# An attention stage with its turning of q and k on VectorE, and its last products in f32r passes

### What does this kernel compute?

```python
x = _rmsnorm(tokens, norm_w)
q = x @ Wq
k, v = jnp.split(x @ Wkv, 2, axis=-1)
q, k, v = (split(q), split(k), split(v))          # (b, heads, n, 64)
q = _head_rmsnorm(q, q_gamma)                     # unit norm, times (gamma + 1) * 8
k = _head_rmsnorm(k, k_gamma)
sim = jnp.einsum('bhid,bhjd->bhij', q, k)
sim = jnp.tanh(sim / SOFTCLAMP) * SOFTCLAMP
attn = jax.nn.softmax(sim * DIM_HEAD ** (-0.5), axis=-1)
out = jnp.einsum('bhij,bhjd->bhid', attn, v)
return out.transpose(0, 2, 1, 3).reshape(b, n, HEADS * DIM_HEAD) @ Wo
```

### What was edited?

VectorE turns q and k with its own transpose, which turns blocks of 32x32. The loads bring the blocks to where they then lie right: each of four transfers per pair fills 32 partitions of q and k in runs of 32 numbers (128 bytes), where one transfer per pair brought runs of 1,536 bytes. The values come by a transfer of their own. Both are loaded two pairs ahead, into two buffers instead of four, and q, k and v lie in three planes in DRAM. VectorE's order in a pair is: turn q, the use of the earlier slot, keep the values' result, turn k, the use of this slot. The reciprocals are kept as a high and a low part in two rows that one f32r pass adds while it spreads them. The product with Wo is made in three f32r passes of high and low parts, for which VectorE splits each quotient (two operations more per pair) and, once at the start, Wo. The bank of px is doubled and the uses are dealt out over the slots anew.

```diff
...
-                            sp.dma_start(qkv_dram[bass.ds(n, 1), :, t * P:(t + 1) * P, a, :].rearrange("n q p d -> p (n q) d"),
+                            sp.dma_start(qkv_dram[bass.ds(n, 1), :, a, t * P:(t + 1) * P, :].rearrange("n q p d -> p (n q) d"),
...
-        wo = s.sb("wo", [P, PAIRS, D])
+        wo, wo_lo = s.sb("wo", [P, PAIRS, D], F32R), s.sb("wo_lo", [P, PAIRS, D], F32R)
         gamma = s.sb("gamma", [P, 2, PAIRS])
         scale = s.sb("scale", [P, PAIRS])
-        qkv = s.sb("qkv", [P, 4, GT, 3, P])
+        qk = s.sb("qk", [P, 2, 2, SEQ])
+        vs = s.sb("vs", [P, 2, GT, P])
...
-        o = s.sb("o", [P, PAIRS, SEQ])
-        rec = s.sb("rec", [P, SEQ])
+        o, o_lo = s.sb("o", [P, PAIRS, SEQ], F32R), s.sb("o_lo", [P, PAIRS, SEQ], F32R)
+        wo_raw = raw[:, 0:PAIRS // 2].rearrange("p a n -> p (a n)").rearrange("p (q d) -> p q d", q=PAIRS)
+        rec, rec_both = s.sb("rec", [P, SEQ]), s.sb("rec_both", [P, SEQ], F32R)
         column = s.sb("column", [P, 2, 32])
...
-        spread = s.sb("spread", [P, 4, 2, DH])
-        turned = s.ps("turned", [P, 2, SEQ])
+        second = s.sb("second", [P, 1])
+        spread = s.sb("spread", [P, 4, 2, DH], F32R)
         pS = s.ps("pS", [P, 2, 2, SEQ])
+        flat = s.ps("flat", [P, SEQ])
         pO = s.ps("pO", [P, SEQ])
-        px = s.ps("px", [P, SEQ])
-        landed = s.sem("landed")
-        qkv_landed = s.sems("qkv_landed", 4)
+        px = s.ps("px", [P, 2, SEQ])
...
+        later = [((0, 0), "spread", 0), ((0, 1), "spread", 1), ((1, 0), "spread", 2), ((1, 1), "spread", 3),
+                 ((2, 0), "sums", 1), ((3, 0), "spread", 4), ((3, 1), "spread", 5), ((4, 0), "spread", 6), ((4, 1), "spread", 7),
+                 ((5, 0), "out", 0), ((5, 1), "out", 1), ((6, 0), "out", 2), ((6, 1), "out", 3)]
+        own = [((7, 0), "sums", 0)]
...
+                def load_qk(n, p):
+                    for c in range(4):
+                        rows = slice(32 * c, 32 * c + 32)
+                        sp.dma_start(qk[rows, p % 2].rearrange("i a (b j) -> i (a b) j", j=32),
+                                     qkv_dram[bass.ds(n, 1), p, 0:2, :, rows].rearrange("n a (b i) j -> i (n a b) j", i=32)
+                                     ).then_inc(qk_landed[p % 2], 16)
+                def load_v(n, p):
+                    sp.dma_start(vs[:, p % 2], qkv_dram[bass.ds(n, 1), p, 2].rearrange("n (t p) d -> p (n t) d", p=P)
+                                 ).then_inc(v_landed[p % 2], 16)
...
+                            coming = (n, p + 2) if p < PAIRS - 2 else (n + 1, p + 2 - PAIRS)
+                            wait_at(sp, k_turned, m + 1, ready)
+                            load_qk(*coming)
                             wait_at(sp, pv_ready, m + 3, ready)
-                            load(*((n, p + 4) if p < 4 else (n + 1, p - 4)))
-                        if p == 5 and not (isinstance(n, int) and n == 0):
-                            wait_at(sp, px_free, USES * n + 1, ready)
+                            load_v(*coming)
...
+                def turn_q(n, p):
                     v, m = p % 2, PAIRS * n + p
+                    wait_at(dve, qk_landed[p % 2], 256 * n + (64 * (p // 2) + 64), ready)
+                    if not (isinstance(n, int) and m == 0):
+                        wait_at(dve, k_free, m, ready)
+                    if not (isinstance(n, int) and m < 2):
+                        wait_at(dve, score_ready, GT * m - GT, ready)
+                    dve.transpose(flat[:], qk[:, p % 2, 0, :]).then_inc(q_turned, 1)
...
-                    dve.tensor_scalar(qT[:, v, :], turned[:, 0, :], scale[:, p:p + 1], None, ALU.mult).then_inc(hi_ready, 1)
-                    wait_at(dve, k_turned, m + 1, ready)
-                    dve.tensor_copy(kT[:, v, :], turned[:, 1, :]).then_inc(hi_ready, 1)
+                    dve.tensor_scalar(qT[:, v, :], flat[:], scale[:, p:p + 1], None, ALU.mult).then_inc(hi_ready, 1)
...
+                def turn_k(n, p):
+                    v, m = p % 2, PAIRS * n + p
+                    wait_at(dve, q_free, m + 1, ready)
+                    dve.transpose(flat[:], qk[:, p % 2, 1, :]).then_inc(k_turned, 1)
+                    wait_at(dve, k_turned, m + 1, ready)
+                    dve.tensor_copy(kT[:, v, :], flat[:]).then_inc(hi_ready, 1)
                     wait_at(dve, hi_ready, 2 * m + 2, ready)
-                    dve.tensor_tensor(kT_lo[:, v, :], turned[:, 1, :], kT[:, v, :].bitcast(F32), ALU.subtract
+                    dve.tensor_tensor(kT_lo[:, v, :], flat[:], kT[:, v, :].bitcast(F32), ALU.subtract
...
+                        dve.tensor_copy(rec_both[:], rec[:]).then_inc(rec_rounded, 1)
+                        wait_at(dve, rec_rounded, 2 * n + which + 1, ready)
+                        dve.scalar_tensor_tensor(out=rec_both[:], in0=rec_both[:].bitcast(F32), scalar=second[:, 0:1],
+                                                 in1=rec[:], op0=ALU.mult, op1=ALU.add).then_inc(rec_ready, 1)
...
-                        dve.tensor_tensor(o[:, which, :], raw[:, which, :], px[:], ALU.mult).then_inc(px_free, 1)
+                        m1 = PAIRS * n + which + 1
+                        dve.tensor_tensor(raw[:, which, :], raw[:, which, :], px[:, bank, :], ALU.mult).then_inc(quotient_ready, 1)
+                        wait_at(dve, quotient_ready, m1, ready)
+                        dve.sem_inc(px_free, 1)
+                        dve.tensor_copy(o[:, which, :], raw[:, which, :]).then_inc(o_high, 1)
+                        wait_at(dve, o_high, m1, ready)
+                        dve.tensor_tensor(o_lo[:, which, :], raw[:, which, :], o[:, which, :].bitcast(F32), ALU.subtract
+                                          ).then_inc(o_ready, 1)
...
+                        coming = None if last_pair(n, p) else (n, p + 1) if p + 1 < PAIRS else (n + 1, 0)
+                        if coming:
+                            turn_q(*coming)
                         if not (isinstance(n, int) and n == 0 and p == 0):
+                            here = use_at(*((n, p - 1, 1) if p else (n - 1, PAIRS - 1, 1)))
+                            if here:
+                                use(*here)
                             keep_raw(*((n, p - 1) if p else (n - 1, PAIRS - 1)))
+                        if coming:
+                            turn_k(*coming)
...
+                        r = row(p, v)
+                        dve.tensor_tensor(spread[:, p, v, :], const.ident[:, r:r + 1].to_broadcast([P, DH]),
+                                          const.ident[:, r + 2:r + 3].to_broadcast([P, DH]), ALU.add).then_inc(spread_set, 1)
...
+                dve.wait_ge(wo_landed, 16)
+                dve.tensor_copy(wo[:], wo_raw).then_inc(wo_high, 1)
+                dve.wait_ge(wo_high, 1)
+                dve.tensor_tensor(wo_lo[:], wo_raw, wo[:].bitcast(F32), ALU.subtract).then_inc(wo_ready, 1)
...
-                def turn_pair(n, p):
-                    m = PAIRS * n + p
-                    if not (isinstance(n, int) and m == 0):
-                        wait_at(pe, q_free, m, ready)
-                        wait_at(pe, k_free, m, ready)
-                    wait_at(pe, qkv_landed[p % 4], 32 * n + (16 * (p // 4) + 16), ready)
-                    for a, count in enumerate((q_turned, k_turned)):
-                        for t in range(GT):
-                            last = pe.transpose(turned[:, a, t * P:(t + 1) * P], qkv[:, p % 4, t, a, :], const.ident[:])
-                        last.then_inc(count, 1)
...
+                            last = pe.matmul(pO[rows, :], vs[:, p % 2, j, rows], pr[:, p % 2, v, j, :],
...
-                        last = pe.matmul(px[:], spread[:, which % 4].rearrange("p v d -> p (v d)"), rec[:], start=True, stop=True)
+                        last = pe.matmul(px[:, bank, :], spread[:, which % 4].rearrange("p v d -> p (v d)"), rec_both[:], start=True, stop=True)
                     else:
+                        wait_at(pe, o_ready, PAIRS * n + PAIRS, ready)
                         tokens = slice(which * P, (which + 1) * P)
                         for p in range(PAIRS):
-                            last = pe.matmul(px[:, 0:D], o[:, p, tokens], wo[:, p, :], start=(p == 0), stop=(p == PAIRS - 1))
+                            for k, (x, by) in enumerate(((o, wo), (o, wo_lo), (o_lo, wo))):
+                                last = pe.matmul(px[:, bank, 0:D], x[:, p, tokens], by[:, p, :], start=(p == 0 and k == 0),
+                                                 stop=(p == PAIRS - 1 and k == 2))
...
                         if here:
                             use(*here)
-                        if not last_pair(n, p):
-                            turn_pair(*((n, p + 1) if p + 1 < PAIRS else (n + 1, 0)))
                         scores(m, p, 2)
                         scores(m, p, 3)
...
-                turn_pair(0, 0)
-                pe.wait_ge(landed, 32)
+                pe.wait_ge(wo_ready, 1)
...
```

(120 more changed lines are left out.)

1 line of the change is left out of this document (removed).

### What does the profiler show before the change?

How to read it: one execution, slowest core, us unless ns; L and a number is a source line. 1 busy time by engine, 2 the same in 40 slices (tenths; PEclk the granted TensorE clock), 3 DMA queues, 4 the chain that set the end, 5 groups by cost and what they waited for, 6 DMA issues and landing times. The chain is left out here.

```text
span 2722.4 us, 50377 instructions
## 1 busy us (share of the span) xinstructions
PE 2221.4 (82%) x15500; PEld 1545.4 (57%) x15500; DVE 1470.1 (54%) x2269; ACT 1192.6 (44%) x1396; POOL 1148.1 (42%) x712
## 2 busy tenths in 40 slices
PE   4079994999879999999998508999587953999978
PEld 1079993777634555455544307998364531666646
DVE  4933334776634444443453593333584568666667
ACT  2022223666567666766673102222123433666622
POOL 2034443777757656765663103444001112444400
PEclk9589996999989999999998858999798975999989
DMA  4859944666632222222220456994301100000001
GB/s 154 328 165 300 300 110 129 200 201 188 190 124 82 71 77 69 89 67 76 69 89 8 150 217 192 303 299 85 106 31 56 58 31 23 24 31 31 24 28 46
DMA packets 246786, 328.35 MB, mean 121 GB/s; under 512 B 12577, under 2 KB 213665, under 8 KB 234017
## 3 DMA queue, kind: packets, MB, share of 16 engines
q1 hardware_dynamic: 228256, 301.93, 33.8%
q0 software_dynamic: 18432, 25.18, 4.9%
HBM read 230.60 MB, written 100.66 MB: 122 GB/s over the span
## 5 line engine op out<-in xcount | busy, mean ns | idle before, releaser
L1129 POOL TENSOR_TENSOR attn_total<-attn_total,attn_pr 128x1024 f32<-128x1024 f32 x128 | 303.9, 2374 | 206.1 <-ACT attn_pr L1151 198.0
L1146 ACT ACTIVATE attn_pr<-attn_pS 128x1024 f32<-128x1024 f32 x256 | 248.1, 1021 | 224.9 <-PE attn_pS L1184 224.9
L1151 ACT ACTIVATE attn_pr<-attn_pr 128x2048 f32<-128x2048 f32 x128 | 244.8, 1912 | 9.8
L1196 PE MATMUL attn_pO<-attn_pr,attn_qkv 128*64 128x512 f32 x1024 | 248.0, 605 | 1.3 <-ACT attn_pr L1151 1.3
L869 POOL TENSOR_TENSOR heads_rn<-heads_ss,const_minus_half 128x16 f32<-128x16 f32 x64 | 207.0, 3248 | 78.0 <-DVE heads_ss L825 77.3
L631 PE MATMUL moe_b_pH<-moe_b_xgT,moe_b_w 128*128 128x128 f32 x1536 | 185.7, 280 | 0.0
L631 PE MATMUL moe_a_pH<-moe_a_xgT,moe_a_w 128*128 128x128 f32 x1536 | 185.1, 280 | 0.0
L631 PEld LDWEIGHTS moe_b_pH<-moe_b_xgT,moe_b_w 128*128 128x128 f32 x1536 | 176.9, 194 | 7.9 <-issue 7.9
L631 PEld LDWEIGHTS moe_a_pH<-moe_a_xgT,moe_a_w 128*128 128x128 f32 x1536 | 176.3, 193 | 7.9 <-issue 7.9
L1125 POOL TENSOR_TENSOR attn_total<-attn_pr 128x1024 f32<-128x1024 f32 x64 | 152.3, 2380 | 60.9 <-ACT attn_pr L1151 56.4
L938 PE MATMUL heads_pc<-heads_w,heads_xT 128*128 128x512 f32 x384 | 153.3, 399 | 8.7 <-DVE heads_xT_lo L818 8.7
(11 more groups left out here) (411 smaller groups left out, 4823.0 us busy)
## 6 DMA issues: line engine op xcount, KB each, us to landing
moe_a_w<-in_w SPq DMA_DIRECT2D x48, 1024.0 KB, 6.1
qkv<-heads_qkv SPq DMA_DIRECT2D x96, 512.0 KB, 3.3
attn_qkv<-qkv SPq DMA_DIRECT2D x64, 768.0 KB, 4.4
moe_b_w<-in_w SPq DMA_DIRECT2D x48, 1024.0 KB, 6.1
moe_a_w<-in_w SPq DMA_DIRECT2D x48, 256.0 KB, 8.8
moe_b_w<-in_w SPq DMA_DIRECT2D x48, 256.0 KB, 8.8
all_x<-x SPq DMA_DIRECT2D x16, 512.0 KB, 5.9
gz<-mamba_proj_gz SPq DMA_DIRECT2D x32, 256.0 KB, 2.0
```

Of the source, the lines that this page charges most:

```text
L1129: pool.tensor_tensor(total[:, p], total[:, p], pr[:, b, :, j, :], ALU.add).then_inc(added, 1)
L1146: act.activation(pr[:, p % 2, :, j, :], pS[:, j % 2], ACT.Tanh).then_inc(tanh_ready, 1)
L1151: act.activation(keys, keys, ACT.Exp, scale=CLAMP * DH ** -0.5).then_inc(exp_ready, 1)
L1196: last = pe.matmul(pO[rows, :], qkv[:, p % 4, j, 2, rows], pr[:, p % 2, v, j, :], start=(j == 0), stop=(j == GT - 1))
```

### How long did it take before?

| what | before |
|---|---|
| time, median of 3 runs | 2726.31 us (2725.0 to 2728.23) |
| the profiled execution | 2724.11 us, span 2722.4 us |
| busy over the span | PE 2221.4, DVE 1470.1, ACT 1192.6, POOL 1148.1 us |
| first values product of attend to the last | 776.2 to 1470.8 us of the span |
| copies of the values' result (one per pair) | 64, from 781.9 to 1471.4 us |
| granted TensorE clock from 775 to 1470 us | 1.00 in every stretch |

### What was predicted before the run?

TensorE bounds attend; its load per sequence falls from 89 to about 71 us, but fixed order holds a sequence at about 81 instead of 88 or 89, saving some 58 us over eight: 2668 us, range 2612 to 2775.

### What happened to the run time?

The edit cost 2.0% of the run time.

The kernel after takes 2782.71 us (median, 2778.59 to 2786.17) beside 2725.65 us for the kernel before: a ratio of 1.0205, 95% interval 1.0191 to 1.0219, so slower by 57 us. All of it lies in attend.

A forecast was written before the change was run, and what follows sets the result against it.

The forecast's parts named there:

- TensorE bounds the stage before: In attend, TensorE, busy 89.06 of 90 us, would lose 8.3 + 6.4 + 3.3 us per sequence, falling to about 71.
- VectorE gains 36 passes a sequence: In attend, turns, splits and reciprocals would add 36 passes, 26 us, to VectorE's 39.16 us, making about 65 us.
- Three engines near their limit: In attend, fixed order would keep a sequence from reaching 71 us; about 81 instead of 88 or 89.
- the two steps of a sequence that hold the products with Wo: In attend, pairs with two Wo products would stay bound by TensorE at about 12.7 us, from 15.
- The landing of the loads: In attend, landing of 128-byte runs, taken as 8 us, would make a loop of about 9.3 us per pair, against 9.9.
- The 3.3 us for 512 KB: Starting figure for landing in attend: 512 KB in 512-byte runs takes 3.3 us.
- The way to the slower side: In attend, short runs cost by count: landing 13 us, a pair about 11.9, kernel near 2785; chance of slower 0.25.

### Why was the prediction wrong?

The main cause of the slowdown: in attend VectorE became the engine that sets the pace, and the passes that the change gave it for splitting quotients and reciprocals often stood waiting for GpSimd: 24 of 64 casts of a quotient, 20 of 64 subtractions, and 14 of 16 last passes of the reciprocals. These passes have all their operands in SBUF, and so do the additions by which GpSimd sums the softmax weights. In the kernel after, the low part of a quotient took 693 ns free and up to 2,823 ns beside an addition, 1,320 on average; the high part 428 and up to 2,658, 1,006 on average; the last pass of the reciprocals 2,526 on average against 751 free. Over 64 quotients and 16 reciprocals that is about 40 + 37 + 28 us, and 7 more for the first pass of the reciprocals (835 against 427 ns): some 112 us of VectorE. The number that shows the price: with the same splits made from PSUM, and nothing made to wait for its own end, the kernel took 2704 us instead of 2783, 78 us less, and beat the 2725 us of the kernel before. With GpSimd's additions cut to 8 of 512 columns it took 2717 us in a single run, without a change to VectorE.

Point by point:

- *TensorE bounds the stage before and loses its transposes, three quarters of the spreads and part of the product with Wo.* This held but for the size of the spread. TensorE was busy 89.06 of 90 us before and 74.56 after. A spread went from 1.05 to 0.43 us from start to start, where I had 0.25; the product with Wo has its 24 instructions 0.12 us apart, 2.9 us as taken.
- *VectorE gains 36 passes a sequence at 0.71 us and comes to 65 us.* This is the step that failed. I priced the new passes with the mean of passes that had PSUM on one side, though the rounding and subtracting of the quotients has none. With the splits from PSUM, and VectorE not made to wait for its own last pass, the sum comes out: 68.1 of 90 us busy (mean of six stretches) at 10.56 us a pair is 64 us a sequence. In the kernel as changed it is 72.1 of 90 (mean of seven stretches) at 11.84 us a pair, 76 us a sequence. Eleven us more than forecast, over eight sequences, is some 90 us of VectorE.
- *Three engines near their limit keep a sequence from reaching 71 us; about 81.* The direction held, the size did not quite: with the splits from PSUM and no wait for the last pass, eight pairs still take 84.4 us on average, for VectorE is full in the pairs with two spreads, 9.72 us for 13 passes. When one pass a pair was then taken from VectorE alone, the kernel fell by 43 us, from 2704 to 2662, so VectorE's load was still a bound there. That 2662 lies near the forecast of 2668 is luck, for the forecast had counted that pass in. And not all of the gap is VectorE's: the two steps of a sequence that hold the products with Wo, forecast at 12.7 us each, took 14.6 and 13.0 us before that pass was taken away and 13.8 and 13.0 after (means of six sequences), and through one of the 13.0 us (1079 to 1092 us of the span) TensorE works without a pause.
- *The landing of the loads, taken as 8 us, sets a bound of 9.3 us a pair.* By an estimate from the issues (2.9 us) and the landing of each (3.1) it was about 6 us. It was no bound in the kernel as changed: with loads in pieces of 512 bytes in place of 128 it took 2784.63 us, no less than with the short ones. (The 3.3 us for 512 KB that I started from was a store's; such a load landed in 4.1.) With the splits from PSUM and no wait for the last pass VectorE still waits 38 us for q and k; longer pieces were not tried there.
- *The way to the slower side: landing takes 13 us, the kernel ends near 2785.* The time came out, the cause did not. A rival that names the right number is not borne out by it; only the loads in pieces of 512 bytes told the two apart.

The lower clock (0.91 after, 1.00 before) goes with the waits: TensorE stood still for up to 7 us, and around the end of such a pause the granted clock was 0.50, the lower of its two levels (1.2 GHz), so that eight values products took 3.54 us instead of 1.94. With the splits from PSUM and no wait for the last pass it was 0.98 to 1.00 again. What the clock alone cost was not measured.

### What carries over to other kernels?

Before work moves to VectorE, look at where each new pass has its operands and what GpSimd does in the same stretch: here a pass took 0.69 us with one operand in PSUM and up to 2.8 us with all of them in SBUF, beside additions of 2.4 us. The move has a price of its own, for a cast within SBUF that met no addition took only 0.43 us. If PSUM has room, write the intermediate there and split it from there. And once the old bound is relieved, add up the engine that received the work pair by pair, in its busiest slot, and not only over the average.

### What did the runs show of the hardware?

The wait is for the whole instruction of the other engine: in the kernel after each of the 24 long casts ends 0.28 to 0.29 us after an addition ends, and each of the 20 long subtractions 0.55 to 0.56 us after. It goes the other way too: 42 of GpSimd's 192 additions took 2.5 to 2.8 us, 39 of them begun while one of these passes was under way, where none took over 2.42 us in the kernel before or with the splits from PSUM. The Trainium skill, page "SBUF — State Buffer", section "SBUF: two separate sides", says that VectorE and GpSimd share one pair of SBUF ports under an exclusive lock, taken by a VectorE operation in a two-port mode or with two SBUF inputs (the latter only against a GpSimd operation that reads SBUF) on one side and a GpSimd operation on the other, and that the later one blocks entirely. The trace agrees: 2.65 us instead of 0.43 for a cast that began 0.02 us after an addition. The turn of q, with a single source in SBUF and its result in PSUM, never waited: 712 to 728 ns in all 64 of its kind.

A pass that reads what the pass just before it wrote starts later. In the timeline with the splits from PSUM and no wait for the last pass, the high part of q starts at 1050.52 and its low part, which needs it, at 1051.37, 0.85 us on; the next, independent pass follows 0.67 us after that. In the kernel before, the parts of q and k were made alternately, and all four started 0.60 to 0.66 us apart. A wait for the engine's own last pass with nothing in between costs more: where VectorE waited for the last pass of a split from PSUM before it gave the bank back, the next pass started 1.18 us after that last one began, instead of 0.61 where it didn't wait.
